# Four staged image pairs against one step-numbered pipeline in a four-layer convolution, attention and expert kernel

**Trace summary.** The page is one execution under the profiler, slowest core; times in us unless marked ns, Lnnn a source line. Parts: engine busy times, 40 slices in busy tenths (PEclk is TensorE's granted clock), DMA queues, the critical chain, the costliest instruction groups (busy, mean ns, idle before and its releaser), DMA issues. The chain is left out here.

```text
span 772.8 us, 11003 instructions
## 1 busy us (share of the span) xinstructions
PE 622.2 (81%) x3298; PEld 339.0 (44%) x3298; DVE 460.5 (60%) x1096; ACT 337.9 (44%) x569; POOL 252.5 (33%) x468
## 2 busy tenths in 40 slices
PE   3773989998746479999999999985449899866997
PEld 2662545555435364444344434432235566553332
DVE  1587444467428817777986986983792566424433
ACT  1441213356523337665575575562442455422222
POOL 5111000133310007776676676672440033420000
PEclk9995895599959759999999999998788999957999
DMA  1055000000000000000000000000000000000000
GB/s 43 25 156 139 1 0 2 1 1 2 1 28 28 0 1 0 1 0 1 1 0 0 0 0 0 0 0 0 0 2 0 2 2 3 2 2 0 14 14 27
DMA packets 11440, 9.59 MB, mean 12 GB/s; under 512 B 4218, under 2 KB 9348, under 8 KB 11396
## 3 DMA queue, kind: packets, MB, share of 16 engines
q1 hardware_dynamic: 11396, 9.04, 4.2%
HBM read 6.94 MB, written 1.05 MB: 10 GB/s over the span
## 5 line engine op out<-in xcount | busy, mean ns | idle before, releaser
L1256 POOL TENSOR_TENSOR h_s<-g_s 128x512 f32<-128x512 f32 x128 | 162.4, 1272 | 95.7 <-ACT g_s L1240 91.5
L1215 DVE TENSOR_TENSOR z_s<-bank,PB 128x1024 f32<-128x1024 f32 x128 | 155.6, 1224 | 56.0 <-PE bank L1182 48.5
L1240 ACT ACTIVATE g_s<-z_s,b 128x1024 f32<-128x1024 f32 x128 | 146.9, 1148 | 84.1 <-DVE z_s L1215 82.0
L1189 PE MATMUL bank<-h_s,W 128*128 128x512 f32 x256 | 131.7, 598 | 6.5 <-ACT y_s L1235 4.1
L1182 PE MATMUL bank<-XN_C,W 128*128 (+1 forms) x256 | 130.1, 592 | 1.0 <-PEq L1112 1.0
L888 DVE TENSOR_REDUCE shiftpad<-bank 128x2 f32<-128x512 f32 (+1 forms) x128 | 72.3, 588 | 75.7 <-PE bank L718 38.1
L871 ACT ACTIVATE ET_all<-bank 128x512 f32<-128x512 f32 (+1 forms) x128 | 59.2, 515 | 97.9 <-PE bank L735 53.9
L1189 PEld LDWEIGHTS bank<-h_s,W 128*128 128x128 f32 x256 | 47.0, 190 | 72.9 <-issue 49.3
L1182 PEld LDWEIGHTS bank<-XN_C,W 128*128 128x128 f32 x256 | 48.1, 190 | 59.1 <-issue 57.0
L937 POOL TENSOR_SCALAR var<-mv 128x2 f32<-128x2 f32 x16 | 3.5, 219 | 180.9 <-DVE mv L926 180.8
L735 PE MATMUL bank<-Qp,Kp 17*128 17x256 f32 x256 | 45.7, 484 | 6.3 <-DVE Qp L899 6.3
(11 more groups left out here) (251 smaller groups left out, 1047.0 us busy)
## 6 DMA issues: line engine op xcount, KB each, us to landing
W<-in_L_ffn_W_dram SPq DMA_DIRECT2D x1, 2048.0 KB, 9.9
xs<-in_x_dram SPq DMA_DIRECT2D x8, 128.0 KB, 2.1
xs<-XN_C SPq DMA_DIRECT2D x8, 128.0 KB, 2.0
out_dram<-y_s SPq DMA_DIRECT2D x4, 256.0 KB, 2.1
Wgate<-in_L_ffn_W_gate_dram SPq DMA_DIRECT2D x1, 256.0 KB, 4.1
Wup<-in_L_ffn_W_up_dram SPq DMA_DIRECT2D x1, 256.0 KB, 4.7
Wdown<-in_L_ffn_W_down_dram SPq DMA_DIRECT2D x1, 256.0 KB, 4.3
wraw<-in_L_conv_W_qkv_dram SPq DMA_DIRECT2D x1, 192.0 KB
```

Of the source, the lines that this page charges most:

```text
L1189: nc.tensor.matmul(bank[7][:, :], W2[:, f % FT, :], h_s[:, f % RING, :], start=(f % FT == 0), stop=(f % FT == FT - 1)).then_inc(s_D.sem, 1)
L1215: nc.vector.tensor_tensor(z_s[:, s % RING, :].rearrange("p (w n) -> p w n", w=2), bank[s % 4][:, None, :].broadcast_to([P, 2, W]), PB[:, b ...
L1240: nc.scalar.activation(g_s[:, s % RING_G, :], z_s[:, s % RING, :], ACT.Gelu, bias=b1[:, s:s + 1]).then_inc(s_g.sem, 1)
L1256: nc.gpsimd.tensor_tensor(h_s[:, s % RING, :], g_s[:, s % RING_G, 0:W], g_s[:, s % RING_G, W:2 * W], ALU.add).then_inc(s_h.sem, 1)
```

**Timings so far.**

| | before |
|---|---|
| time, median of 3 (range) | 769.65 us (767.66 to 781.45) |
| profiled execution, its own time / span | 774.49 us / 772.8 us |
| TensorE matmul busy | 622.2 us (81%) |
| VectorE / ScalarE / GpSimd busy | 460.5 / 337.9 / 252.5 us |
| mean granted TensorE clock | 0.889 of full speed |

**Reference program.**

```python
# layer 0: attention over the 256 positions of an image, no heads
attn = softmax(einsum('bnm,bmk->bnk', b, c), axis=-1)      # b, c, d are 1x1 projections of x
x = gamma * (attn @ d) + x
# layer 1: 8 heads of 16, 256 x 256 scores for each image and head
x = x + proj(softmax(q @ k * scale) @ v)                   # of the group-normed x
t = to_tokens(x)                                           # (8, 256, 128)
# layer 2: self attention of the tokens, then the big experts
t = t + softmax(n @ n.T) @ n                               # n = layer norm of t
for i in range(2):                                         # top-2 gates; every expert is computed
    w_in = n * top_p[..., i:i + 1]
    h = gelu(einsum('btd,edf->ebtf', w_in, W1) + b1)       # 8 experts x 512 hidden
    out = out + einsum('ebtf,efd->btd', h, W2) + b2_sum
# layer 3: 8 heads, RMS norm and rotary on q and k, causal window of 32 tokens
t = t + softmax(where(window, q @ k, -inf)) @ v @ W_o
t = t + shared_silu_expert(n) + sum_e combine[e] * silu_expert_e(n)   # 8 experts x 64 hidden, top 2
```

**Change tried.** All blocks become one block with one list of numbered steps, 0 to 223, on every engine. Tables give the step at which each pair, or image, begins each stage. From step 36 on, every step holds one turn of the big experts (up, gates, and seven steps later down), 128 in all. Beside them stand the first attention of images 4 to 7, the token attention of pairs 1 to 3, the preparation of layer 3 of pairs 0 to 2, and the windowed attention of images 8 to 13 (layer-3 images are counted from 8). Steps 0 to 35 hold layer 0 of all pairs and the attention of images 0 to 3. Steps 172 to 223 hold the small experts, and what the last pair still needs. PSUM banks are handed out by purpose: one bank for the projected tile of a big turn (four before), one for the sum on the way down, four for scores, two for the rest. GELU runs in place, two turns in each of four consecutive steps out of eight. The square roots of the norms and the scaling of the normed rows move to GpSimd. The warm-up matmuls ahead of each attention are gone, the token attention's input is read where it lies and not copied by DMA, and the residual of the last layer is added by TensorE in PSUM.

```diff
+FF_AT = 36
+GELU_AT, DOWN_LAG = 5, 7
+Z_RING, H_RING = 8, 6
+L0_AT = (0, 3, 6, 9)
+P1_AT = (8, 12, 30, 44)
+ATT_AT = (9, 13, 17, 21, 33, 41, 49, 57, 89, 97, 121, 129, 153, 161, 185, 189)
+TAIL_AT = (22, 30, 50, 66, 106, 138, 170, 198)
+L2_AT = (27, 37, 61, 77)
+SPREAD_AT = (35, 45, 69, 101)
+END_AT = tuple(FF_AT + FT * (g + 1) + DOWN_LAG for g in range(GROUPS))
+PREP_AT = tuple(FF_AT + FT * g + 45 for g in range(3)) + (177,)
+ROUTER_AT = (113, 145, 177, 205)
+EXPERT_AT = (172, 178, 200, 211)
+LAST = 224
+
+U_BANK, D_BANK, QUAD_BANK, MISC = (0,), 2, 3, (1, 7)
...
-        D_LAG, RING, RING_G = 4, 4, 2
-
...
-                        if exists(i, s - 4):
-                            pe.wait_ge(s_z.sem, s_z.after(i, s - 3))
-                        nc.tensor.matmul(bank[s % 4][:, :], W1[:, s // 4, s % 4 * P:(s % 4 + 1) * P],
-                                         XN_C[:, bass.ds(i * W, W)], start=True, stop=True).then_inc(s_U.sem, 1)
-                    f = s - D_LAG
-                    if exists(i, f) and (new or f < 0):
-                        if f == 0 and exists(i, f - 1):
-                            pe.wait_ge(s_ys.sem, s_ys.after(i, 0))
-                        pe.wait_ge(s_h.sem, s_h.after(i, f + 1))
-                        nc.tensor.matmul(bank[7][:, :], W2[:, f % FT, :], h_s[:, f % RING, :],
-                                         start=(f % FT == 0), stop=(f % FT == FT - 1)).then_inc(s_D.sem, 1)
-                    if s == Y_TURN and exists(i, -1):
-                        pe.wait_ge(s_ys.sem, s_ys.after(i, 0))
-                        for t in range(TILES):
...
+            def ff_up(t):
+                g, f = divmod(t, FT)
+                if f == 0:
+                    pe.wait_ge(*emptied("l2_xT", g))
+                to = take("u", t, U_BANK[t % len(U_BANK)])
+                nc.tensor.matmul(to[:, :], W1[:, f // 4, f % 4 * P:(f % 4 + 1) * P], XN_C[:, pair(g)], start=True, stop=True).then_inc(filled("u", t)[0], 1)
+
+            def ff_down(t):
+                g, f = divmod(t, FT)
+                pe.wait_ge(s_h, t + 1)
+                if f == 0:
+                    take("d", g, D_BANK)
+                ins = nc.tensor.matmul(bank[D_BANK][:, :], W2[:, f, :], h_s[:, t % H_RING, :], start=(f == 0), stop=(f == FT - 1)).then_inc(s_dn, 1)
...
+            prepare()
+            for s in range(LAST):
+                for g in range(GROUPS):
+                    layer0(g, s - L0_AT[g])
+                if s == 0:
+                    prepare_rest()
+                if 0 <= s - FF_AT < TURNS:
+                    ff_up(s - FF_AT)
+                for a in range(2 * IMAGES):
+                    k = s - ATT_AT[a]
+                    if k in (4, 6):
+                        scores_turned(a, k // 2 - 2)
+                    if k in (5, 7):
+                        values(a, k // 2 - 2)
+                    if k == 8:
+                        turn_o(a)
+                for ap in range(2 * GROUPS):
+                    tail(ap, s - TAIL_AT[ap])
+                for g in range(GROUPS):
+                    project1(g, s - P1_AT[g])
+                    prep3(g, s - PREP_AT[g])
+                for a in range(2 * IMAGES):
+                    k = s - ATT_AT[a]
+                    if k in (0, 2):
+                        scores(a, k // 2)
+                    if k in (1, 3):
+                        turn_shifts(a, k // 2)
+                if 0 <= s - FF_AT - DOWN_LAG < TURNS:
+                    ff_down(s - FF_AT - DOWN_LAG)
+                for g in range(GROUPS):
+                    layer2(g, s - L2_AT[g])
+                    if s == SPREAD_AT[g]:
+                        spread_gates(g)
+                    ff_end(g, s - END_AT[g])
+                    route(g, s - ROUTER_AT[g])
+                    expert(g, s - EXPERT_AT[g])
...
+            def gelu(t):
+                f = t % FT
+                act.wait_ge(*emptied("u", t))
+                z = z_s[:, t % Z_RING, :]
+                nc.scalar.activation(z, z, ACT.Gelu, bias=b1[:, f:f + 1]).then_inc(s_g, 1)
...
+                k = s - FF_AT - GELU_AT
+                if 0 <= k and k % 8 < 4:
+                    for t in (k // 8 * 8 + k % 8 * 2, k // 8 * 8 + k % 8 * 2 + 1):
+                        if t < TURNS:
+                            gelu(t)
...
+            def ff_gate(t):
+                g, f = divmod(t, FT)
+                if f == 0:
+                    for w in range(2):
+                        dve.wait_ge(*emptied("pb", (g, w)))
+                if t >= Z_RING:
+                    dve.wait_ge(s_h, t - Z_RING + 1)
+                dve.wait_ge(*filled("u", t))
+                nc.vector.tensor_tensor(z_s[:, t % Z_RING, :].rearrange("p (w n) -> p w n", w=2),
+                                        content("u", t)[:, None, :].broadcast_to([P, 2, W]), PB[:, g % 2, :, :], ALU.mult).then_inc(emptied("u", t)[0], 1)
...
+            def hidden(t):
+                pool.wait_ge(s_g, t + 1)
+                if t >= H_RING:
+                    pool.wait_ge(s_dn, t - H_RING + 1)
+                nc.gpsimd.tensor_tensor(h_s[:, t % H_RING, :], z_s[:, t % Z_RING, 0:W], z_s[:, t % Z_RING, W:2 * W], ALU.add).then_inc(s_h, 1)
...
-                                hold(pe)
-                                nc.tensor.matmul(bank[4 + s % 2][:, :], expert_rows[:, s * P:(s + 1) * P],
-                                                 wT[:, bass.ds(i * W, W)], start=True, stop=True).then_inc(s_rw.sem, 1)
-                        n = s - 1
-                        if n >= 0:
```

More of the change, by code:

```diff
@@ L42, with __init__ @@
 FT = EXPERTS * FF // P
+TURNS = GROUPS * FT
 EH = 64
+BLOCKS = 5
 WIN = 32
 KEYS = WIN + P
+PARTS = 3
 NO_KEY = -1.0e30
[L49 to L62, removed]
+FF_AT = 36
[13 more added lines that the diff above has]
+U_BANK, D_BANK, QUAD_BANK, MISC = (0,), 2, 3, (1, 7)
+XG_BANK, XU_BANK, XW_BANK = (0, 3), (4, 6), 5
 class Chain:
[L69 to L73, removed]
+    def __init__(self, eng, sem):
+        self.eng, self.sem, self.count = eng, sem, 0
     def __call__(self, ins):
@@ L77, in __call__ @@
         self.count += 1
[L78 to L83, removed]
+        self.eng.wait_ge(self.sem, self.count)
 def bass_conv_attn_hybrid_kernel(nc, A, out):
@@ L92, in sem, with filled, emptied, content @@
             return ctx.enter_context(nc.semaphore(name))
[L94 to L100, removed]
-        bank = [ctx.enter_context(nc.psum_tensor(f"bank{k}", [P, 512], F32)) for k in range(8)]
+        bank = [ctx.enter_context(nc.psum_tensor(f"bank{k}", [P, 512], F32)) for k in range(8)]
+        bank_filled = [sem(f"bank{k}_filled") for k in range(8)]
+        bank_emptied = [sem(f"bank{k}_emptied") for k in range(8)]
+        fills = [0] * 8
+        turn_of = {}
+        def filled(what, i):
+            b, n = turn_of[what, i]
+            return bank_filled[b], n
+        def emptied(what, i):
+            b, n = turn_of[what, i]
+            return bank_emptied[b], n
+        def content(what, i):
+            return bank[turn_of[what, i][0]]
         R = sb("R", [P, TOKENS])
         XN_C = sb("XN_C", [P, TOKENS])
-        XN_T = sb("XN_T", [P, TOKENS])
-        R_C = sb("R_C", [P, TOKENS])
         ident = sb("ident", [P, P])
-        ones = sb("ones", [P, P])
         identb = sb("identb", [P, P], BF16)
         bandb = sb("bandb", [P, 2, KEYS], BF16)
-        band = sb("band", [P, 2, KEYS])
         bandTb = sb("bandTb", [P, 2, KEYS], BF16)
         groups4 = sb("groups4", [P, P])
-        wraw = sb("wraw", [P, 8, P])
         Wbc = sb("Wbc", [P, P])
@@ L176, in bass_conv_attn_hybrid_kernel, with part @@
-        ntmp = sb("ntmp", [P, 2 * TILES * 2 * HEADS])
-        top2 = sb("top2", [P, TOKENS // P, 8])
-        gate = sb("gate", [P, 5, TOKENS // P])
-        y_s = sb("y_s", [P, W])
-        idle = sem("idle")
+        early = sb("early", [P, 6 * 1024])
+        def part(at, size):
+            return early[:, at:at + size]
+        q_s, xT_s = part(0, W), part(512, W)
+        v_s = part(1024, W).rearrange("p (t c) -> p t c", c=P)
+        E0 = part(1536, 1024).rearrange("p (b t n) -> p b t n", b=PAIR, t=NT)
@@ new lines, in bass_conv_attn_hybrid_kernel @@
+        ET0 = part(2560, 1024).rearrange("p (b t n) -> p b t n", b=PAIR, t=NT)
+        r_s = part(3584, W)
+        wraw = part(4096, 1024).rearrange("p (k c) -> p k c", c=P)
+        band = part(5120, 2 * KEYS).rearrange("p (t k) -> p t k", t=2)
+        rows_f = part(5440, EXPERTS * EH)[0:3 * EXPERTS, :].rearrange("p (e f) -> p e f", f=EH)
+        ones = part(5952, P)
+        E2, ET2 = (part(n, 1024).rearrange("p (b t n) -> p b t n", b=PAIR, t=NT) for n in (0, 1024))
+        qk3 = part(0, 1024).rearrange("p (t c) -> p t c", t=TILES)
@@ new lines, in bass_conv_attn_hybrid_kernel @@
+        gm = sb("gm", [P, GROUPS, PAIR, 2])
+        Q = sb("Q", [P, 2, 2, W])
+        K = sb("K", [P, 2, 2, W])
+        V = sb("V", [P, 2, TILES, HEADS, ROWS])
```

(141 more changed lines are left out.)

1902 lines of the change are left out of this document (825 added, 1077 removed).

**Effect.** New time over old: 1.0234, so slower.

The changed kernel takes 784.17 us (780.43 to 787.53, ten runs), the kernel before 771.59 us (759.64 to 781.45, ten runs). The ratio is 1.0234, 95% interval 1.0186 to 1.0281; it is not the quotient of these medians, because it leaves out the executions of the kernel before that fell into a slower state (772.9 us and more, and its profiled one of 774.49 us). The profiled span is 784.1 us.

The account below looks back on a forecast made before the run. TensorE, busy 622 of 773 us, was taken to bound the kernel. Steps 0 to 35 at 130 us, the middle at 400 and the tail at 105 gave 635; 20 for engines stepping in order made 655 us, range 610 to 715.

Parts of the forecast that it names:

- about 150 us of TensorE idle time: Whole kernel before: TensorE loses about 150 us idle, mostly outside the big experts; independent work is put beside the chains.
- late results that hold the other engines: Whole kernel: engines step in order, so one late result holds the next step of three others; 20 us added.
- the way to a slower kernel: Big turns: one bank makes up and gates follow each other, 2.3 us a turn; middle 500, whole 780; slower 0.05.
- The sections of the sum: Steps 0 to 35, steps 36 to 171 and the tail: 130, 400 and 105 us, 635 together.
- Front: Steps 0 to 35: load, layer 0 and half the first attention, with the chains overlapped about 130 us.
- Middle: Steps 36 to 171: 128 turns at 1.9 us (243), attention shares, about 50 us more, less 15 for clock: 400 us.
- its shares of the attentions: Middle: half the first attention's 117 us busy and three quarters of the windowed one's 89.
- its 50 us for token attention and preparation: Middle: about 50 us added to the turns and attention shares for token attention and preparation.
- Tail: Behind the middle: last pair's norm, preparation, two images of attention, router and small experts, a chain of short steps, about 105 us.
- the floor: Whole kernel with TensorE dense: 622 us busy less 17 for warm-up matmuls and some 30 for better clock, about 575 us.
- a better clock: TensorE's granted clock, 0.79 to 0.89 outside the big experts, improves: some 30 us off the floor, 15 off the middle.

**Why the forecast of 655 us was wrong by 129 us.**

**The main cause.** The forecast took the kernel before to have about 150 us of TensorE idle time that independent work would fill, and put down 20 us for late results that hold the other engines. That step failed: TensorE's idle time is 146 us in the changed kernel, 78 of it beside the big turns. The idle time moved with the work.

It can be measured within the frame of the changed kernel (one block, numbered steps) and with the effect of the single bank for the projected tile taken out: with the stages one after another and two banks for the big turns the kernel took 797.3 us, with the stages beside the turns and a second bank in the steps without attention 775.0 us. So the overlap itself is worth 22 us. By the windows of these two, 244 us went from the front (124) and the tail (120) into the middle, and the middle grew by 222 us. TensorE was busy for 171 us of what was moved and idle for the other 73. In the middle the same work added 152 us of busy time and 70 us of idle time (8 before, 78 after). So of the 22 us gained 19 are busy time that got shorter and 3 are idle time filled.

Why the busy time got shorter was not tried; the granted clock is 0.75 and 0.80 in the front and tail that the work left, and 0.94 in the middle. The busy part could not be hidden, since a big turn leaves TensorE no room: 227 of 238 us busy in the kernel before. The idle part came back, by the most likely reading, because each engine has one ordered stream, so that a shift, a normed row or a gate that comes late holds the big turn behind it too. The waits fit that: with the second bank TensorE's wait before the up matmuls fell from 34 to 7 us, and its waits before GpSimd's normed rows, the router's weights and the normed queries and keys rose from 14 to 37 us. No run gave the streams another order, so this reason is argued and not shown.

**Why it became slower.** From the kernel before (764.6 us beside these runs) three steps lead to the changed one. The one-block frame without overlap, with two banks, costs 33 us (797.3). The overlap gives 22 back (775.0). One bank for the projected tile, instead of a second in the steps without attention, costs the last 7 to 9 (784.2, measured beside another set of runs of the kernel before; ratio 1.023 against 1.015). The profile of the kernel before is of an execution of 774.5 us, so only 22 of the 33 us can be placed; 21 of them lie in the tail by the spans (267 against 246 us, TensorE busy 195 against 187, granted clock 0.80 against 0.88). What in the tail does it, the missing warm-up matmuls, the finer turns of the router or the bank order, was not tried.

**The single bank.** The forecast named it as the way to a slower kernel, with 2.3 us a turn, over 4 beside attention, 500 us for the middle and 780 us in all. The bare turn was nearly right (2.41 to 2.51 us), and the total came close by luck: a step beside attention took 3.4 us, the middle 470, and the forecast's own sections with 500 us in the middle add up to 755 and not 780. Without overlap the bank costs 97 us (894.3 against 797.3). With overlap it costs 7 to 9, as far as a second bank in the steps without attention can show: other work stands in the gap that the bank opens, and TensorE waits 34 us before the up matmuls instead of 71. That is also why the overlap looks worth 110 us when one bank is kept (894.3 against 784.2): it repairs mostly what the one bank had cost. I gave this way a chance of 0.05. The sum should have carried it as a term: 128 turns at 2.5 us are 320 us for the middle before anything is put beside them, not 243.

**The sections of the sum.** Front: 130 us forecast, 164 measured. What the forecast had listed for it, the load, layer 0 and half the first attention, was sized right: the last scores of image 3 are done at 130 us. The other 34 us end with the norm, the token attention and the gates of the first pair, which must be over before its first big turn; the forecast had put them under the middle, with those of all pairs. The eight groups of four heads of images 0 to 3 follow each other every 8.9 us, from 65.9 to 127.9 us, at a granted clock of 0.57; in the kernel before the sixteen came every 6.1 us, at 0.79. Middle: 400 forecast, 470 measured; the busy part of the forecast was right (392 us measured), and the 78 us of idle time were missing, with 20 us put down for the whole kernel. The 74 steps beside an attention were priced well: 3.6 us each by the forecast's 1.9 for the turn and its shares of the attentions, 3.4 measured. The 53 without one took 3.8 us each, where 1.9 and its 50 us for token attention and preparation make 2.8; these steps are 50 us of the miss. Tail: 105 forecast, 150 measured, on the last pair's chain at a granted clock of 0.78.

**The clock.** Some 30 us of the floor, and 15 of the sum, were to come from a better clock. The middle got 0.95, where the big turns had had 1.00 alone, and front and tail fell from 0.81 and 0.88 to 0.76 and 0.78; the mean went from 0.889 to 0.876 (executions of the kernel before under 770 us have 0.897 to 0.916). With 23 more matmuls in the front the clock rose from 0.63 to 0.88 between 66 us and the first turn, and the kernel stayed at 785.6 us. That run bought the clock with work, so what the clock alone costs in the front stays open.

**Table loads.** The forecast left them out. GELU and the exponential now alternate on ScalarE, 36 loads of 1283 ns against 7. A square instead of GELU left 8 and gained 15 to 19 us (784.2 to 765.5), 16 of them in the middle. ScalarE's busy time fell by 38 us. The Trainium skill, "ScalarE: Activation LUTs", section "What ACT_TABLE_LOAD costs", gives about 1283 ns for the load, and the trace agrees; it adds a drain that brings a switch to about 2.66 us. By that the 28 loads saved would be 74 us of ScalarE time, an estimate. The trace does not bear the drain out: 21 of the 36 loads stand between two instructions without a wait, and from the end of the one to the start of the other are 1.31 us. Of the 38 us saved on ScalarE less than half came off the middle. But the loads do not simply fall into ScalarE's idle time either: the ten ahead of the exponentials began only after the scores had come, behind 52 us of waiting.

**Busy time as a floor.** I read 622 us busy as work and the rest as room. But the same work is busy for longer at a low clock: one instruction of the up matmul takes 592 ns in the median and up to 1222 ns. TensorE's busy time was 638 us with less work, since 17 us of warm-up matmuls were gone. The Trainium skill, "Perfetto Trace Analysis", section "Identifying the Most-Contended Engine", warns that matmul busy time is no good measure of the distance to the limit. Here it was 81% in both kernels while the time went up 2.3%.

**What to carry to other kernels.**

Before stages are put side by side, look at the densest of them: where the bounding engine is already 95% busy, moved work adds nearly its full busy time (152 of 171 us here), and its idle time may come along (70 of 73 us). Ask too what the first turn of the dense stage has to wait for: that part cannot stand beside it. Price the loop through each buffer that gets fewer copies (matmul, consumer, matmul again) and compare it with the present turn, first without the overlap. Stages with different activation functions, once interleaved, pay for switches that they did not have: 29 more loads here, and with 28 of them gone the kernel was 15 to 19 us faster.

**What the runs showed that I had not expected.**

- Two shared PSUM banks were near their limit: with one of them the kernel took 857.7 us against 784.2, and 51 us of the 73 fell in front of the first big turn, where the layers' chains take turns in them.
- Raising the granted clock from 0.63 to 0.88 over a hundred microseconds of short attention matmuls gained nothing net of the 23 matmuls that it took, although TensorE is shown 80% busy there.
- Three frictions taken away together, a missing second bank in the steps without attention, slow row scaling on GpSimd and the table loads (9, 7 and 19 us alone), gave 31 us, nearly their sum.
- Row scaling on VectorE in place of GpSimd gained 5 to 7 us, 2 of them beside the big turns, although TensorE had stood 18 us before those rows.
